# Filter loads of a long convolution on a second DMA queue, x in one transfer per channel

### What is the reference?

```python
hx = _implicit_filter(z, Xw1, Xb1, Xw2, Xb2, Xw3, Xb3, Xwo, Xfreq, t, deltas)
hy = _implicit_filter(z, Yw1, Yb1, Yw2, Yb2, Yw3, Yb3, Ywo, Yfreq, t, deltas)
k = jnp.einsum('ijk,imk->ijmk', hx, hy)[0]
k = jnp.transpose(k, (2, 0, 1))
fft_size = 2 * L
k_f = jnp.fft.rfft2(k, s=(fft_size, fft_size)) / fft_size
u_f = jnp.fft.rfft2(x.astype(jnp.float32), s=(fft_size, fft_size))
y = jnp.fft.irfft2(u_f * k_f, s=(fft_size, fft_size))[..., :L, :L]
out = y + x * bias[:, None, None]
```

### Which lines change?

ScalarE issues the filter loads of turns 1 to 15 on its own queue, at the end of each channel's step, after it has evacuated `psz`. The X filter, until now one transfer whose source repeats 32 rows four times by a leading dimension of stride 0, becomes four transfers of 32 rows each, in turn 0 too, where SyncE still issues it. x of a channel comes in one transfer with rows of 8 KB instead of two with rows of 4 KB, and the host lays x out for that. SyncE keeps x, turned x and the stores, and waits for one semaphore instead of three ahead of x.

```diff
+        def load_t_x(engine, i, c, landed):
+
+            src = bass.AP(grev.tensor, (TURN * i + c) * GROW, [[1, TILE], [1, S]])
+            for g in range(IMAGES):
+                engine.dma_start(t_stage[TILE * g:TILE * g + TILE, c, 0, :], src).then_inc(landed, 16)
+
+        def load_t_y(engine, i, c):
+            src = bass.AP(grev.tensor, (C + TURN * i + c) * GROW, [[1, P], [1, S]])
+            engine.dma_start(t_stage[:, c, 1, :], src).then_inc(t_landed[c], 16)
...
-            def load_x(i, q):
-
-                c, half = q // 2, slice(q % 2 * SUBS // 2, (q % 2 + 1) * SUBS // 2)
-                src = x[bass.ds(TURN * i + c, 1), q % 2, :, :].rearrange("o p e -> p (o e)")
-                sp.dma_start(x_raw[:, c, half, :].rearrange("p u j -> p (u j)"), src).then_inc(x_landed[c], 16)
+            def load_x(i, c):
+                src = x[bass.ds(TURN * i + c, 1), :, :].rearrange("o p e -> p (o e)")
+                sp.dma_start(x_raw[:, c, :, :].rearrange("p u j -> p (u j)"), src).then_inc(x_landed[c], 16)
...
-            def load_t_x(i, c, landed):
-                src = bass.AP(grev.tensor, (TURN * i + c) * GROW, [[0, IMAGES], [1, TILE], [1, S]])
-                sp.dma_start(t_stage[:, c, 0, :], src).then_inc(landed, 16)
...
             for c in range(2, TURN):
-                load_x(0, 2 * c)
+                load_x(0, c)
                 load_side(0, 2 * c - 4)
-                load_x(0, 2 * c + 1)
                 load_side(0, 2 * c - 3)
-                load_t_x(0, c, t_landed[c])
-                load_t_y(0, c)
+                load_t_x(sp, 0, c, t_landed[c])
+                load_t_y(sp, 0, c)
...
                     if not last:
 
-                        sp.wait_ge(t_split, TURN * i + c + 1)
                         sp.wait_ge(z_product, TURN * i + c + 1)
-                        sp.wait_ge(t_raw_done, TURN * i + c + 1)
-                        load_t_x(i + 1, c, t_landed[c])
-                        load_t_y(i + 1, c)
-                        load_x(i + 1, 2 * c)
-                        load_x(i + 1, 2 * c + 1)
+                        load_x(i + 1, c)
...
                     if not last or c + 1 < TURN:
                         evacuate(i, c + 1, psz)
+                    if not last:
+
+                        act.wait_ge(t_split, TURN * i + c + 1)
+                        load_t_x(act, i + 1, c, t_landed[c])
+                        load_t_y(act, i + 1, c)
...
-    x_pieces = x.reshape(images, channels, 2, SUBS // 2, TILE, seq).transpose(1, 2, 0, 4, 3, 5)
+    x_pieces = x.reshape(images, channels, SUBS, TILE, seq).transpose(1, 0, 3, 2, 4)
```

More of the change, by code:

```diff
@@ L158, in store_y @@
                 sp.dma_start(dst, y_out[:, q, :, :, :].rearrange("p a k j -> p (a k j)")).then_inc(y_stored[q], 16)
-            def load_t_x(i, c, landed):
-                src = bass.AP(grev.tensor, (TURN * i + c) * GROW, [[0, IMAGES], [1, TILE], [1, S]])
-                sp.dma_start(t_stage[:, c, 0, :], src).then_inc(landed, 16)
-            def load_t_y(i, c):
-                src = bass.AP(grev.tensor, (C + TURN * i + c) * GROW, [[1, P], [1, S]])
-                sp.dma_start(t_stage[:, c, 1, :], src).then_inc(t_landed[c], 16)
             def store_rows(f):
@@ L179, in _ @@
             sp.dma_start(bias_bc[:, :], bias.partition_broadcast(P)).then_inc(bias_landed, 16)
-            for q in range(4):
-                load_x(0, q)
+            load_x(0, 0)
+            load_x(0, 1)
             sp.wait_ge(rows_ready[0], 1)
@@ L187, in _ @@
             sp.wait_ge(rows_stored[0], 32)
-            load_t_x(0, 0, t_first_landed)
-            load_t_x(0, 1, t_landed[1])
+            load_t_x(sp, 0, 0, t_first_landed)
+            load_t_x(sp, 0, 1, t_landed[1])
             sp.wait_ge(rows_stored[1], 32)
-            load_t_y(0, 0)
-            load_t_y(0, 1)
+            load_t_y(sp, 0, 0)
+            load_t_y(sp, 0, 1)
             for c in range(2, TURN):
-                load_x(0, 2 * c)
+                load_x(0, c)
                 load_side(0, 2 * c - 4)
-                load_x(0, 2 * c + 1)
                 load_side(0, 2 * c - 3)
-                load_t_x(0, c, t_landed[c])
-                load_t_y(0, c)
+                load_t_x(sp, 0, c, t_landed[c])
+                load_t_y(sp, 0, c)
             for q in range(PAIRS - 4, PAIRS):
@@ L329, in split_t @@
                 k = c % TURN
-                act.wait_ge(t_landed[k], 32 * (i + c // TURN) + (32 if k else 16))
+                act.wait_ge(t_landed[k], 80 * (i + c // TURN) + (80 if k else 16))
                 nc.scalar.copy(t_hi[:, k, :, :], t_stage[:, k, :, :]).then_inc(t_hi_done, 1)
@@ L335, in split_x @@
                 k = c % TURN
-                act.wait_ge(x_landed[k], 32 * (i + c // TURN + 1))
+                act.wait_ge(x_landed[k], 16 * (i + c // TURN + 1))
                 nc.scalar.copy(x_hi[:, c % 2, :, :], x_raw[:, k, 0:SPLIT, :]).then_inc(x_hi_done, 1)
@@ L346, in _ @@
             split_x(0, 1)
-            act.wait_ge(t_first_landed, 16)
+            act.wait_ge(t_first_landed, 16 * IMAGES)
             nc.scalar.copy(t_hi[:, 0, 0, :], t_stage[:, 0, 0, :]).then_inc(first_hi, 1)
@@ L496 @@
     args = [
-        given("x_dram", x_pieces.reshape(channels, 2, P, SUBS // 2 * seq)),
+        given("x_dram", x_pieces.reshape(channels, P, SUBS * seq)),
         given("x_turned_dram", x_turned.reshape(channels, 2, P, 4 * seq)),
```

### Where does the old version spend its time?

The page is one execution under the profiler, slowest core; times in us unless marked ns, Lnnn a source line. Parts: engine busy times, 40 slices in busy tenths (PEclk is TensorE's granted clock), DMA queues, the critical chain, the costliest instruction groups (busy, mean ns, idle before and its releaser), DMA issues.

```text
span 652.1 us, 25989 instructions
## 1 busy us (share of the span) xinstructions
PE 590.8 (91%) x10951; PEld 508.2 (78%) x10951; DVE 435.4 (67%) x670; ACT 235.6 (36%) x456; POOL 0.2 (0%) x4
## 2 busy tenths in 40 slices
PE   8699999999989889999989999989989889989887
PEld 2598888877877878877877877877877778878775
DVE  5258776676676676676676676676675766776775
ACT  2234434234234234234334334334334234334231
POOL 0000000000000000000000000000000000000000
PEclk9789999999999999999999999999999999999999
DMA  5899999999999999999999999999999999999974
GB/s 171 248 344 367 356 347 344 326 367 338 347 352 350 347 354 338 350 368 351 347 358 352 331 366 344 336 358 343 338 343 321 354 332 352 367 340 356 354 286 195
DMA packets 74014, 219.10 MB, mean 336 GB/s; under 512 B 7696, under 2 KB 24848, under 8 KB 74000
## 3 DMA queue, kind: packets, MB, share of 16 engines
q1 hardware_dynamic: 74000, 218.89, 95.2%
HBM read 151.56 MB, written 67.31 MB: 336 GB/s over the span
## 4 chain that ended last, share of the span: by engine, by line
SPq 75%; issue 10%; PE 9%; DMA 3%; DVE 2%; ACT 0%; DVEq 0%
SPq L166 23%; SPq L148 18%; SPq L158 14%; SPq L153 13%; SPq L162 6%; PE psz L257 4%; DMA x_raw<-x_dram 2%; PE psy L257 1%; DVE z_lo L419 1%; PE psy L230 1%; PE psy L295 1%; PE psy L296 1%; PE psy L297 1%; DMA t_stage<-filters_reversed 1%; SPq L215 1%
## 5 line engine op out<-in xcount | busy, mean ns | idle before, releaser
L431 DVE SCALAR_TENSOR_TENSOR y_out<-x_side,bias_bc,psy 128x512 f32<-128x512 f32 x256 | 174.0, 744 | 1.1 <-PE psy L297 1.0
L419 DVE TENSOR_TENSOR z_lo<-psz,z_hi 128x512 fp32r<-128x512 f32 x252 | 156.2, 683 | 20.5 <-ACT z_hi L343 20.5
L295 PE MATMUL psy<-z_hi,t_hi 128*128 128x512 f32 x384 | 156.9, 409 | 0.3 <-DVE y_out L431 0.3
L257 PE MATMUL psz<-t_raw,x_raw 32*128 32x32 f32 (+4 forms) x5040 | 155.2, 273 | 0.2 <-issue 0.2
L257 PEld LDWEIGHTS psz<-t_raw,x_raw 32*128 32x128 f32 x5040 | 153.6, 188 | 0.4 <-issue 0.4
L296 PE MATMUL psy<-z_hi,t_lo 128*128 128x512 f32 x384 | 150.3, 391 | 0.0
L297 PE MATMUL psy<-z_lo,t_hi 128*128 128x512 f32 x384 | 149.7, 390 | 0.0
L257 PE MATMUL psz<-t_hi,x_hi 32*128 32x256 f32 x1512 | 96.0, 288 | 52.1 <-DVE z_lo L419 52.1
L412 DVE TENSOR_TENSOR x_lo<-x_raw,x_hi 128x768 fp32r<-128x768 f32 x64 | 61.2, 958 | 121.5 <-ACT x_hi L337 121.5
L343 ACT CAST z_hi<-psz 128x512 fp32r<-128x512 f32 x252 | 128.8, 597 | 35.7 <-PE psz L257 35.7
L257 PEld LDWEIGHTS psz<-t_hi,x_hi 32*128 32x128 f32 x1512 | 75.1, 187 | 77.7 <-DVE z_lo L419 71.3
(11 more groups left out here) (34 smaller groups left out, 60.9 us busy)
## 6 DMA issues: line engine op xcount, KB each, us to landing
x_raw<-x_dram SPq DMA_DIRECT2D x128, 512.0 KB, 8.1
x_side<-x_turned_dram SPq DMA_DIRECT2D x128, 512.0 KB, 11.9
out_dram<-y_out SPq DMA_DIRECT2D x128, 512.0 KB, 11.4
t_stage<-filters_reversed SPq DMA_DIRECT2D x128, 128.0 KB
nets<-networks SPq DMA_DIRECT2D x2, 194.0 KB, 2.5
decay_sb<-decay SPq DMA_DIRECT2D x1, 128.0 KB, 2.9
filters_reversed<-grow SPq DMA_DIRECT2D x4, 32.0 KB, 1.9
filters_reversed<-idle SPq DMA_DIRECT2D x1, 64.0 KB, 2.7
```

What stands on the lines that cost most here:

```text
L257: mm = pe.matmul(bank[:, g // 2, g % 2, jc, 0:n], x_part[rows, u, jc * P:jc * P + P], t_part[rows, at + TILE * u:S + at], start=start, sto ...
L295: pe.matmul(ps, hi, z_hi[:, s, q, h, :, :], start=start, stop=False)
L419: nc.vector.tensor_tensor(z_lo[:, c % 2, q, :, a, :], bank[:, q, a, :, :], z_hi[:, c % 2, q, :, a, :].bitcast(F32), ALU.subtract).then_inc ...
L431: nc.vector.scalar_tensor_tensor(out=y_out[:, q, h, :, :], in0=x_side[:, q, h, :, :], scalar=scale, in1=psy[:, s, h, :, :], op0=ALU.mult, ...
```

### What were the times without the change?

| what | value |
|---|---|
| median of 3 runs | 653.37 us (649.6 to 654.28) |
| profiled execution, its span | 653.89 us, 652.1 us |
| TensorE busy | 590.8 us (91%) |
| VectorE, ScalarE busy | 435.4 us (67%), 235.6 us (36%) |
| DMA moved | 219.10 MB, mean 336 GB/s |
| DMA packets | 74014, of them 7696 under 512 B and 24848 under 2 KB |
| chain that ended last | 75% on SyncE's queue (SPq) |
| x, turned x, stores: one transfer | 512 KB, 128 of each; median 8.1, 11.9 and 11.4 us to landing |
| filters: one transfer | 128 KB, 128 in all |

### Faster or slower?

New time over old: 0.9133, so faster.

| what | before | after |
|---|---|---|
| median | 653.83 us (649.6 to 655.18) | 596.68 us (595.22 to 597.38) |
| ratio, 95% interval | | 0.9133 (0.9087 to 0.9179) |
| profiled execution, its span | 653.89, 652.1 us | 595.22, 593.1 us |

The kernel is 57 us faster, 8.7%. The windows of the changed kernel (columns as in the earlier trace rows) show TensorE busy without a break, and the same bytes moved faster.

A forecast was written before the change was run, and what follows sets the result against it. The prediction took the supply of x, not TensorE, to bound the kernel. From 653 us it took 26 us, about half of TensorE's 52 us wait, and 1 us for the start, giving 626 us, range 603 to 655.

The forecast's parts named there:

- The prediction's sum: For the whole kernel: 653 - 26 - 1 = 626 us, range 603 to 655.
- the right bound: In the channel loop: the supply of x, not TensorE, limits the kernel; TensorE waits 52.1 us in all for z_lo.
- the right direction: For the whole kernel: faster with chance 0.68, same 0.14, slower 0.18.
- about half: In TensorE's waits for z_lo: better spread filter rows and longer x rows win back about half of the 52 us.
- the term of 26 us: In the sum for the whole kernel: 26 us taken off 653 for the part of TensorE's wait won back.
- 389 GB/s per busy time in the tail: In the tail, without filter loads: engines move 389 GB/s per busy time against 358 before; filters cost more than their bytes.
- a wrong sign: At the kernel's start: 1 us expected to be lost, yet written as - 1 in 653 - 26 - 1 = 626 us.
- busy share of 98%: Between 120 and 400 us: the DMA engines are 98% busy at 351 GB/s while a channel takes 9.8 us.
- The rival that came true: In the X filter's load: four engines carry it and hold up the rest; balance gives 653 - 52 = 601 us; chance 0.25.
- The longer rows: In the loads of x: longer rows, with better spread filter rows, win back about half of the 52 us.
- Issues on ScalarE: Ahead of z_hi: five held issues at about 1.4 us add 7 us, a channel takes some 10.6, ending at about 700.

### Why was the prediction wrong?

**The main cause, shown.** The X filter's old transfer had a source whose leading dimension was 4, and 4 of the 16 DMA engines carried all its 128 rows. With that transfer alone split into four of 32 rows, on the old single queue and with x in two transfers, the kernel took 597.86 us, against 652.41 before and 596.68 with everything. With everything but that split it took 630.33 us. With the same rows in two transfers of leading dimension 2 it took 845 us (one run). The number of engines is read from the small packets: 7696 before and 11,536 after the split alone. The 3840 more are 60 per channel, 4 x 16 - 4. The 16 is measured too: taking away 64 transfers of x took away 1024 small packets.

**The prediction's sum was the step that failed.** It found the right bound (x comes late, TensorE waits 52.1 us in all) and the right direction, but let better spread rows and longer rows win back "about half" of those 52 us, for 626 us in the range 603 to 655. All but 3.2 us of the wait went. So the term of 26 us was mis-sized: 48.9 us of the wait went, and the split alone made the kernel 54.6 us shorter. The half had no row behind it, and the prediction's own rows pointed further. It noted 389 GB/s per busy time in the tail, where no filters are loaded; at that rate the 9.83 us that a channel took at 351 GB/s come to 8.87 us with the engines always busy, just what TensorE needs (an estimate). The sum also has a wrong sign: it takes off the 1 us that it says is lost at the start, where its own terms make 628 us. Nothing was lost there: the first product with `z_lo` began at 34.3 us, against 40.0 before (36.2 with the split alone).

The DMA engines' busy share of 98%, which the prediction quoted, reads as capacity nearly used up; whether the half came from it, the prediction does not say. With the split alone the same data packets, of the same sizes on the same queue, moved at 386 GB/s between 120 and 400 us against 351. The trace's packet records show how the share misleads:

```
4 KB packets        median ns   mean ns   share of their time in packets over 1.5x the median
before                 159       178.7      13.3%
X filter split only    159       166.1       3.8%
everything             159       163.4       2.8%
```

The median is 159 ns in each. Before, 3.8% of the packets take over 1.5 times that, up to 2771 ns, and a stretched packet counts as busy for all its length; with the split alone 1.4% do. What a stretched packet waits for, these records do not show.

**The rival that came true** was in the prediction: four engines carry the X filter and hold up the rest, 601 us, with a chance of 0.25. The prediction said that no row shows single engines. Yet the page's count of small packets could have settled it. Before, 448 plain transfers (128 each of x, turned x and stores, and 64 Y filters) at 16 completions make 7168. The 64 X filters make 256 at 4 each or 1024 at 16. The start's own completions and 128 bias rows of 256 B account for the rest of 7696 only with 256; with 1024 the sum would already be 8192. The 16 is what the Trainium skill, "DMA: Bandwidth & Descriptors", states in its section on the semaphore's 16, and the later runs agree (1024 for 64 transfers).

**A sum by engine would have been near.** By the median packets of the trace (159 ns for 4 KB, 46 ns for 1 KB), an engine has per channel 768/16 = 48 rows of x, turned x and stores and 8 of the Y filter. It adds 32 X filter rows if four engines carry that, or 8 if sixteen do. That is 48 x 159 + 40 x 46 ns = 9.5 us or 48 x 159 + 16 x 46 ns = 8.4 us, an estimate. TensorE's own work is 8.87 us. By this estimate the four engines are slower than TensorE, and sixteen evenly loaded ones are faster: the limit moves from DMA to TensorE. Measured per channel (280 us by its matmul records, 170 a channel): 9.8 us before, 9.4 with the old transfer on its own queue and long rows of x, and TensorE busy throughout with the split.

**Load alone is not all of it on one queue.** With the X filter on two engines the same estimate gives 48 x 159 + 72 x 46 ns = 10.9 us, and 12.9 were measured (280 us, 3680 matmuls, one run). There SyncE is held in the issue behind the X filter's for a median 4.3 us, against 0.35 with the split, and in one stretch of 3 us the DMA moves 87 GB/s. The packet records show two packets at a time in flight for 1.5 us of that stretch, and two or fewer for 11.7% of the time from 120 to 400 us. That reads as two engines working off their rows with the others empty, while SyncE is still in an earlier issue. What holds the issue, and how many rows an engine can have waiting, was not measured.

**The longer rows were counted as a gain, and none was seen.** Alone on the old queue, beside the uneven transfer, they made the kernel slower, 705.65 us; in the changed kernel a row of 8 KB takes 335 ns on average against 2 x 163 for two of 4 KB, so there is nothing in them there either. The Trainium skill, "Perfetto Trace Analysis", section "DMA Optimizations", says that batching transfers of 2 KB into 4 KB or 8 KB can raise throughput much. No run here tests that step; from 4 KB to 8 KB the runs show no gain.

**Issues on ScalarE** were the feared way to a slower kernel, about 700 us, if they were held as SyncE's were. They took a median 0.384 us for each X filter piece and 0.358 for the Y filter, and TensorE waited for `z_lo` once. With the load even, SyncE's issues were not held either: it waited 362.8 us in all for results to store, where it had waited 32.8 (before, then after):

```profile
SPq L158 <- DVE y_out L431: 32.8, 14, 8.0
...
SPq L166 <- DVE y_out L430: 362.8, 126, 7.1
```

What the second queue and longer rows add beyond the split, 596.68 against 597.86 us, is within the intervals; without the split the two together won 22 us (630.33 against 652.41), and 75 us against the longer rows on one queue (705.65).

### What carries over to other kernels?

For each transfer ask how many DMA engines carry it: a short leading dimension, as of a source repeated with stride 0, can put a small load on a few engines, and 128 KB of 3.25 MB per channel then sets the time of the whole. Count small packets against transfers, and sum the rows of the most loaded engine; a mean busy share near 100% does not say that the engines are even. Before adding a queue, even out the load on the one there is.

### What did the runs show of the hardware that was not expected?

- The DMA's mean busy share stays at 0.98 while the rate is 10% under what the same packets reach (351 against 386 GB/s): packets stretched far beyond their median of 159 ns count as busy, and the share goes up to 1.02 with the even load.
- One uneven transfer costs far more than its bytes: 4 engines instead of 16 for 4% of the bytes cost 54.6 us of 652, and 2 engines cost 193 us more than 4 (one run).
- With the uneven transfer on two engines, just two packets of 4 KB are in flight for 1.5 us on end, back to back at 159 ns, while SyncE is held in an issue (4.3 us in the median) and no other row starts.
- 8 KB rows on a queue that an uneven transfer holds up cost 8% (705.65 us), with 443 ns a row against 335 where the load is even.
